# Two margins of 32 bytes ahead of tiles that TensorE reads

## Chip, cores and metric

The kernel runs on one core of one Trainium2 chip. The metric is the device time of one launch in microseconds; the time given for a kernel is the median of its runs.

## What is computed

One transformer block in float32 on x of 4 x 1024 x 512. The modulation vectors come from silu(c) times wmod; ga and gb are clamped away from zero. Attention has 16 heads of 32, with rotary positions and a causal mask; the MLP has an inner width of 2048.

```python
mod = (_silu(L0_c) @ L0_wmod).reshape(L0_c.shape[0], 6, 1, -1)
sa, ca, ga, sb, cb, gb = (mod[:, 0], mod[:, 1], mod[:, 2], mod[:, 3], mod[:, 4], mod[:, 5])
ga = (2 * (ga >= 0) - 1) * jnp.maximum(jnp.abs(ga), 0.25)
gb = (2 * (gb >= 0) - 1) * jnp.maximum(jnp.abs(gb), 0.25)
h = _layernorm(x, axis=-1) * (1 + ca) + sa
x = x + ga * _L0_attn_ref(h, L0_attn_Wq, L0_attn_Wk, L0_attn_Wv, L0_attn_Wo)
h = _layernorm(x, axis=-1) * (1 + cb) + sb
x = x + gb * _L0_ffn_ref(h, L0_ffn_w_gate_up, L0_ffn_w_down)
```

with `_L0_ffn_ref` being silu(h Wg) * (h Wu) times Wdown.

## The kernel before

The four stages follow each other, each a block in which five engines run their own list and wait on semaphores: `project` (q, k, v), `attend`, `merge` (output projection, second layer norm) and `mlp`. Every large product is made of three matmuls (PASSES): a float32 operand is split into a high part, copied by ACT into float32r, and a low part, the difference, made by DVE or POOL; hi x hi, hi x lo and lo x hi are summed in PSUM. A matmul has a moving tile (up to 512 columns) and a stationary tile (128 columns), the weights, loaded by an instruction of their own which the page calls PEld.

`project` goes over 8 tiles of 512 rows (4 batches, u = 0 and 1). For each tile PE makes 8 rotary products in 4 pairs (L570: the moving tile is h, the stationary one w) and 4 value products (L582: the moving tile is w, the stationary one h), 12 matmuls each, and between them the transposes of the next tile (L560, from xn). DVE multiplies with cos and sin (L366 to L369), POOL rotates (L444, L445), ACT makes r_hi (L492), which first waits for the store that frees the buffer, POOL makes r_lo (L450), and SP stores both (L302). ACT copies the values out (L499). Tiles 0 to 5 are in a loop. Ahead of tile 6 PE makes the remaining modulations (L634); when their gates are stored, SP issues the 12 loads of the first group's q and k (`stage_terms`, L168), and only then the stores of tiles 6 and 7. In tile 7 the score products of the attention's first group (L115) stand between the matmuls; when its last pair is done, SP issues the second group's 12 loads ahead of the last store.

`attend` goes over 16 groups of 4 heads; PE alternates score products for the coming group (L115) with those of the running one (L890). The four groups of a batch keep their q and k in tiles called top, second, third and attend (qs3, ks3).

`mlp` goes over 8 tiles of 512 rows, and for each over 8 chunks of 256 inner columns: gate-up (L1482, 48 matmuls a chunk: the moving tile is feed_hh or feed_hl, the stationary one the gate-up weights), then the down projection of the chunk before (L1578, 24 matmuls: moving wd, stationary hid). The weights of chunks 0 and 1 lie in `feed_first_gu`, those of chunks 2 to 7 in `mlp_wg`. Gate-up of chunks 0 and 1 stands together, then they alternate with the down projection; at a tile's end two down projections stand together.

Where a tile starts follows from the order of allocation. A tile begins at the next multiple of 32 bytes in its partition, on the left going up from 16,512 (modc) and, for the feed tiles (side="right"), on the right going down from 229,344, which is 32 above a multiple of 64. Nearly all tiles are multiples of 64 bytes long. In `project` three tiles of 16 bytes each (neg_half, eps, warm) take 32 bytes apiece, so that what follows them starts 32 off. The starts of the tiles that PE reads, by their remainder to 64 bytes:

| matmul | moving tile | stationary tile |
|---|---|---|
| project L570 | h (154,016 and up): 32 | w (60,480 to 109,632): 0 |
| project L582 | w: 0 | h: 32 |
| project L560 | ident: 0 | xn: 32 |
| project L634 | slots: 0 | c_act: 32 |
| attend L890, L115 | q or k: 0 | k or q: 0 |
| merge L667 | wo (60,480): 0 | ct (76,864): 0 |
| mlp L1482, chunks 0 and 1 | feed_hh, feed_hl (204,768 to 221,152): 32 | feed_first_gu (172,000 and up): 32 |
| mlp L1482, chunks 2 to 7 | feed_hh, feed_hl: 32 | mlp_wg (16,768 to 115,072): 0 |
| mlp L1578 | wd (115,072 and up): 0 | hid (145,792 and up): 0 |

By their remainder to 128, top starts at 0 and second, third and attend at 64; w, wo and ct at 64; mlp_wg, wd and hid at 0; the feed tiles at 96. All slices that matmuls take from these tiles begin at multiples of 512 bytes in them. third_q begins at 93,248, the attend tiles at 126,144 and 142,528.

Of the kernel before, what the change touches and what calls it, by code (L numbers as in the profile page):

```python
# [24 lines left out]
P = 128  # L25
# [9 lines left out]
SUB = TILE // P  # L35
# [26 lines left out]
class RowMaxima:  # L62
# [10 lines left out]
    def __init__(self, nc, ctx):  # L73
        def sb(name, shape, dt=F32):
            return ctx.enter_context(nc.sbuf_tensor(f"top_{name}", shape, dt))

        def sem(name):
            return ctx.enter_context(nc.semaphore(f"top_{name}"))

        self.nc = nc  # L80

        with nc.sbuf_tensor("slots", [P, 4, KT, D], F32) as slots:
            self.slots = slots
        self.q, self.k = sb("q", [P, HG, S], F32R), sb("k", [P, HG, S], F32R)
        self.ident = sb("ident", [P, P])
        self.ident_r = sb("ident_r", [P, P], F32R)
        self.mask_r = sb("mask_r", [P, P], F32R)
        self.maxima = sb("maxima", [P, HG, self.QT])
        self.first = sb("first", [P, HG, self.QT // 2])
        self.m_hi, self.m_lo = sb("hi", [HG * self.QT, P], F32R), sb("lo", [HG * self.QT, P], F32R)  # L90

        self.v_out, self.v_stored = sb("v_out", [P, SUB, D]), sem("v_stored")
        self.V_STORED = 4 * DMA * (NT + 1)

        operands = [self.ROWS + 2, HG, S]
        with nc.sbuf_tensor("second_q", operands, F32R) as self.second_q, nc.sbuf_tensor("second_k", operands, F32R) as self.second_k:
            self.second_staged = sem("second_staged")
        self.const_done = sem("const_done")
        self.unit_done, self.unit_read, self.merged = sem("unit_done"), sem("unit_read"), sem("merged")
        self.m_hi_done, self.m_stored = sem("hi_done"), sem("stored")  # L100
# [70 lines left out]
def project(nc, top, x, wqkv, cT, wmod, cos, sin, ident_d, mask_d, q_d, k_d, v_d, gates, modc):  # L171
# [12 lines left out]
    with ExitStack() as ctx:  # L184
        def sb(name, shape, dt=F32):
            return ctx.enter_context(nc.sbuf_tensor(f"project_{name}", shape, dt))
# [7 lines left out]
        mask_in = sb("mask_in", [P, P])  # L194
        cos_sb, sin_sb = sb("cos_sb", [P, 2, TILE]), sb("sin_sb", [P, 2, TILE])
        half_p = sb("neg_half", [P, SUB])
        eps, warm = sb("eps", [P, SUB]), sb("warm", [P, SUB])

        QUAD = P // KT
        c_in, c_act = sb("c_in", [P, KT, B]), sb("c_act", [P, KT, QUAD])  # L200
# [1187 lines left out]
class Feed:  # L1388
# [14 lines left out]
    def __init__(self, nc, ctx, h_d, w_guT, w_downT):  # L1403
        def sb(name, shape, dt=F32):
            return ctx.enter_context(nc.sbuf_tensor(f"feed_{name}", shape, dt, side="right"))

        def sem(name):
            return ctx.enter_context(nc.semaphore(f"feed_{name}"))

        self.nc = nc  # L1410
        self.h_t = h_d.rearrange("(t p) (i c) -> t i p c", p=P, i=self.HI)
        self.w_guT, self.wd_t = w_guT, w_downT.rearrange("(n c p) d -> n p c d", c=self.CHUNK, p=P)
        self.buf = [sb(f"raw{i}", [P, self.ITEM]) for i in range(2)]
        self.h = [sb(f"h{part}", [P, KT, TILE], F32R) for part in "hl"]
        self.first_gu = [sb(f"first_gu_{part}", [P, self.CHUNKS, 2, KT, self.CHUNK * P], F32R) for part in "hl"]

        self.x1, self.h_stored = sb("x1", [P, SUB, D]), sem("h_stored")
        self.raw_in = [sem(f"raw_in{i}") for i in range(2)]
        self.hi_done, self.lo_done = sem("item_hi"), sem("item_lo")
        self.down_done, self.gu_done = sem("down"), sem("gu")  # L1420
# [272 lines left out]
def block_program(nc, x, wqT, wkT, wvT, woT, w_guT, w_downT, cT, wmod, cos, sin, ident, mask, out):  # L1693
    def scratch(name, shape):
        return nc.dram_tensor(name, shape, F32).ap()

    q_d = [scratch(f"q_{part}", [B * D, S]) for part in ("hi", "lo")]
    k_d = [scratch(f"k_{part}", [B * D, S]) for part in ("hi", "lo")]
    v_d = scratch("v", [B * 2 * S, D // 2])
    ctx_d = scratch("ctx", [B * D, S])  # L1700
    h_d = scratch("h", [NT * P, KT * TILE])
    x1_d = scratch("x1", [T, D])
    gates = scratch("gates", [B, 2, D])
    with nc.sbuf_tensor("modc", [P, 4, B, KT], F32) as modc, ExitStack() as feed_ctx:
        with ExitStack() as ctx:
            top = RowMaxima(nc, ctx)
            project(nc, top, x, (wqT, wkT, wvT), cT, wmod, cos, sin, ident, mask, q_d, k_d, v_d, gates, modc)
            to_come = ForMerge(nc, ctx, top)
            with nc.psum_tensor("gu0", [P, 2, TILE], F32) as gate_up0, nc.psum_tensor("gu1", [P, 2, TILE], F32) as gate_up1:
                gu = [gate_up0, gate_up1]  # L1710
            attend(nc, top, to_come, x, woT, gates, q_d, k_d, v_d, ctx_d)
            feed = Feed(nc, feed_ctx, h_d, w_guT, w_downT)
            merge(nc, top, to_come, gu, feed, x, ctx_d, x1_d, h_d, modc)
        mlp(nc, gu, feed, gates, x1_d, out)
# [32 lines left out]
```

## Time and profile before

| | |
|---|---|
| runs | 2226.37, 2220.38, 2219.87 us |
| median | 2220.38 us |
| span of the profiled execution, first to last instruction | 2216.6 us |
| PE busy | 2110.6 us (95%), 11060 matmuls |
| DVE, POOL, ACT busy | 45%, 34%, 32% |

The profile is of one execution. Its span leaves out what lies before the first and after the last instruction, so it is read against the median with the difference of 3.8 us in mind. Each row gives an engine, a line, what is written from what, the count, and times; matmuls overlap, so the time that a matmul takes of PE in a row of them is the distance between starts, not its duration.

### The profile page before, as it was taken

How to read it: one execution, taken by the hardware profiler on the slowest of the kernel's cores; microseconds unless marked ns; L12 is line 12 of the kernel's file. 1: busy time of each engine (PE TensorE's matmuls, PEld its weight loads, DVE VectorE, ACT ScalarE, POOL GpSimd, SP SyncE). 2: the span in 40 equal slices, each digit the busy share in tenths (PEclk: the TensorE clock that was granted, in tenths of full speed). 3: DMA queues.
4: the chain of work that ended last, by engine and by line, in shares of the span. 5: the costliest groups of instructions: out<-in, count | busy, mean ns of one | idle time of the engine just before them, and what ended most of it. 6: DMA issues, size and time to landing. Idle time of an engine off the chain costs nothing. (4 is left out here: it accounts for less than half of the span.)

```text
span 2216.6 us, 30979 instructions
## 1 busy us (share of the span) xinstructions
PE 2110.6 (95%) x11060; PEld 1539.3 (69%) x11060; DVE 996.8 (45%) x1571; ACT 713.7 (32%) x1312; POOL 760.7 (34%) x473
## 2 busy tenths in 40 slices
PE   6999986799999999998879999999999999999998
PEld 5888864355555555546768888888888888888886
DVE  7575654577777777756961221212212121121211
ACT  2222212455655555572213222212212222222211
POOL 4565542244433434455644321211212111121211
PEclk9999997899999999999999999999999999999999
DMA  7545649977868768223773220211212012120210
GB/s 279 198 160 181 149 162 163 127 106 104 112 105 115 107 99 117 70 91 139 260 251 114 76 91 29 90 38 47 71 38 90 28 58 70 39 89 28 90 38 19
DMA packets 127510, 234.82 MB, mean 106 GB/s; under 512 B 9616, under 2 KB 43696, under 8 KB 126384
## 3 DMA queue, kind: packets, MB, share of 16 engines
q1 hardware_dynamic: 120944, 222.98, 42.0%
q10 hardware_dynamic: 6464, 10.52, 1.4%
q8 instruction: 59, 0.97, 0.2%
q14 instruction: 43, 0.35, 0.1%
HBM read 157.43 MB, written 75.51 MB: 105 GB/s over the span
## 5 line engine op out<-in xcount | busy, mean ns | idle before, releaser
L1643 DVE TENSOR_TENSOR mlp_hid<-gu,mlp_sg 128x512 f32<-128x512 f32 x128 | 88.3, 691 | 793.6 <-ACT mlp_sg L1608 793.6
L1047 ACT ACTIVATE attend_probs<-attend_trans 128x512 f32<-128x512 f32 (+3 forms) x768 | 335.8, 492 | 284.0 <-PE attend_trans L890 281.1
L1608 ACT ACTIVATE mlp_sg<-gu 128x512 f32<-128x512 f32 x128 | 76.3, 598 | 587.1 <-PE gu L1482 573.7
L130 DVE TENSOR_REDUCE top_maxima<-attend_score 128x1 f32<-128x384 f32 (+3 forms) x330 | 196.4, 632 | 106.1 <-PE attend_score L121 105.9
L1482 PE MATMUL gu<-feed_hh,mlp_wg_l 128*128 128x512 f32 x768 | 211.0, 396 | 0.0
L1482 PE MATMUL gu<-feed_hl,mlp_wg_h 128*128 128x512 f32 x768 | 210.5, 395 | 0.0
L1482 PE MATMUL gu<-feed_hh,mlp_wg_h 128*128 128x512 f32 x768 | 210.1, 395 | 0.0
L1476 POOL TENSOR_TENSOR mlp_wd1l<-feed_raw,mlp_wd1h 128x1024 fp32r<-128x1024 f32 x32 | 76.9, 2402 | 315.9 <-ACT mlp_wd1h L1467 314.8
L1089 POOL TENSOR_SCALAR_AFFINE_SELECT attend_probs<-attend_probs 128x512 f32<-128x512 f32 x128 | 81.5, 637 | 293.3 <-ACT attend_probs L1047 293.3
L130 DVE TENSOR_REDUCE top_first<-attend_score 128x1 f32<-128x512 f32 x240 | 155.3, 684 | 34.5 <-PE attend_score L115 33.9
L1482 PEld LDWEIGHTS gu<-feed_hl,mlp_wg_h 128*128 128x128 f32 x768 | 144.3, 188 | 35.7
L1482 PEld LDWEIGHTS gu<-feed_hh,mlp_wg_l 128*128 128x128 f32 x768 | 144.2, 188 | 34.8
L1482 PEld LDWEIGHTS gu<-feed_hh,mlp_wg_h 128*128 128x128 f32 x768 | 144.2, 188 | 34.4
L1476 POOL TENSOR_TENSOR mlp_wd0l<-feed_raw,mlp_wd0h 128x1024 fp32r<-128x1024 f32 x32 | 76.9, 2402 | 264.2 <-ACT mlp_wd0h L1467 264.2
L906 PE MATMUL attend_acc<-attend_probs,attend_vs 128*32 128x512 f32 (+3 forms) x1536 | 165.3, 503 | 1.1 <-POOL attend_probs L1089 0.7
L1679 POOL TENSOR_TENSOR feed_x<-feed_x,mlp_y 128x512 f32<-128x512 f32 x32 | 40.5, 1288 | 232.4 <-DVE mlp_y L1655 232.4
L1110 POOL TENSOR_TENSOR top_v_out<-attend_probs 128x2048 f32<-128x2048 f32 x16 | 73.5, 4594 | 94.9 <-ACT attend_probs L1047 94.9
L1578 PE MATMUL down<-mlp_wd0l,mlp_hid0h 128*128 128x512 f32 x256 | 100.2, 391 | 0.0
L1578 PE MATMUL down<-mlp_wd1l,mlp_hid1h 128*128 128x512 f32 x256 | 100.1, 391 | 0.0
L1578 PE MATMUL down<-mlp_wd1h,mlp_hid1h 128*128 128x512 f32 x256 | 100.0, 391 | 0.0
L1578 PE MATMUL down<-mlp_wd0h,mlp_hid0h 128*128 128x512 f32 x256 | 100.0, 391 | 0.0
L1578 PE MATMUL down<-mlp_wd0h,mlp_hid0l 128*128 128x512 f32 x256 | 99.7, 389 | 0.0
(191 smaller groups left out, 3968.2 us busy)
## 6 DMA issues: line engine op xcount, KB each, us to landing
feed_raw<-w_downT SPq DMA_DIRECT2D x63, 512.0 KB, 3.6
project_xt<-x SPq DMA_DIRECT2D x8, 1024.0 KB, 5.8
q_hi<-project_r_hi SPq DMA_DIRECT2D x16, 512.0 KB, 2.8
q_lo<-project_r_lo SPq DMA_DIRECT2D x16, 512.0 KB, 3.7
k_hi<-project_r_hi SPq DMA_DIRECT2D x16, 512.0 KB, 2.8
k_lo<-project_r_lo SPq DMA_DIRECT2D x16, 512.0 KB, 3.7
v<-top_v_out SPq DMA_DIRECT2D x32, 256.0 KB, 3.9
attend_vs<-v SPq DMA_DIRECT2D x16, 512.0 KB, 23.6
```

Source lines behind the costliest of these rows:

```text
L130: self.nc.vector.reduce_max(to, scored, AX.X).then_inc(self.unit_read, 1)
L906: last = nc.tensor.matmul(acc[i * DK:(i + 1) * DK, 0, off:], vs[g][:, j, i * DK:(i + 1) * DK], probs[s % BUFS][:, i, off:], start=j == 0, ...
L1047: nc.scalar.activation(probs[s % BUFS][:, i, off:], trans[:, (s * HG + i) % RING, off:], ACT.Exp, scale=SCALE).then_inc(exp_done, 1)
L1089: nc.gpsimd.affine_select(block_, block_, [[0, HG], [1, P]], ALU.is_ge, 0.0, base=0, channel_multiplier=-1).then_inc(masked, 1)
L1110: nc.gpsimd.tensor_tensor(total[:], so_far[:], probs[s % BUFS][:], ALU.add).then_inc(added, 1)
L1476: compute.tensor_tensor(lo, self.buf[slot][:], raw(hi), ALU.subtract).then_inc(self.lo_done, 1)
L1482: last = self.nc.tensor.matmul(to, w[ws][:, at, side, k, m * P:(m + 1) * P], self.h[hs][:, k], start=(step == 0), stop=(step == 3 * KT - 1))
L1578: last = nc.tensor.matmul(down[:, s], hid_s[n % 2][hs][:, m, s * P:(s + 1) * P], wd[n % 2][ws][:, m], start=(n == 0 and m == 0 and one == ...
L1608: nc.scalar.activation(sg[m][:], gu[m][:, 0], ACT.Silu).then_inc(sg_done, 1)
L1643: nc.vector.tensor_tensor(hid[m][:], gu[m][:, 1], sg[m][:], ALU.mult).then_inc(hid_done, 1)
L1679: nc.gpsimd.tensor_tensor(x1[:, s], x1[:, s], y[s % 2][:], ALU.add).then_inc(x2_done, 1)
```

## The change

Two tiles of 32 bytes that nothing uses are allocated: one behind `warm` in `project`, one on the right ahead of the feed tiles.

```diff
@@ -194,7 +194,7 @@
         half_p = sb("neg_half", [P, SUB])
-        eps, warm = sb("eps", [P, SUB]), sb("warm", [P, SUB])
+        eps, warm, _ = sb("eps", [P, SUB]), sb("warm", [P, SUB]), sb("margin", [P, 8])
 
         QUAD = P // KT
@@ -1408,6 +1408,7 @@
         self.nc = nc
+        sb("margin", [P, 8])
         self.h_t = h_d.rearrange("(t p) (i c) -> t i p c", p=P, i=self.HI)
```

In `project` all tiles from c_in to r_lo start 32 bytes higher, among them c_act, xn and the four h, which then begin at multiples of 64 (and h at 64 of 128, as w does). On the right all feed tiles start 32 bytes lower: raw, hh, hl, first_gu and x1 begin at multiples of 64 (hh, hl and first_gu at 64 of 128). No other tile moves, and no instruction is added, removed or moved.

## Rows read from the trace of the kernel before

**Rows 1.** The page's head and part 1: busy time, share, instructions.

```profile
span 2216.6 us, 30979 instructions
...
PE 2110.6 (95%) x11060; PEld 1539.3 (69%) x11060; DVE 996.8 (45%) x1571; ACT 713.7 (32%) x1312; POOL 760.7 (34%) x473
```

**Rows 2.** The page's part 4: the chain that ended last, by line.

```profile
PE gu L1482 32%; PE down L1578 16%; POOL feed_x L1679 0%; POOLq L1492 0%; DVE mlp_hid L1643 0%; DVE mlp_y L1655 0%; ACT mlp_sg L1608 0%; PEldq L1596 0%; PEldq L1595 0%; DVEq L1642 0%; POOLq L1678 0%
```

**Rows 3.** Stretches: us, busy (count) by engine, granted clock, DMA; in the MLP.

```profile
1200.00:1400.00 200.00, 200.00 (x867) 162.46 (x866) 37.05 (x54) 48.39 (x68) 48.26 (x22) 1.00 0.20 65
```

**Rows 4.** Stretches, in the projection stage.

```profile
100.00:135.00 35.00, 35.00 (x160) 28.40 (x159) 22.78 (x36) 9.05 (x12) 21.46 (x14) 1.00 0.51 180
```

**Rows 5.** The chain in order of time: start, us, what; 1256 to 1330.

```profile
1267.20 10.92 PE down L1578 x48
1278.12 21.82 PE gu L1482 x96
...
1305.41 11.21 PE gu L1482 x48
```

**Rows 6.** The same over the whole span: first and last of 48 such pieces.

```profile
1172.52 11.21 PE gu L1482 x48
...
2186.28 11.21 PE gu L1482 x48
```

**Rows 7.** PE in order of time: start, us, what; projection stage, tile 0.

```profile
49.65 1.10 PE L570 MATMUL pair<-project_h0l,project_wkh 128*128 128x512 f32 x4
...
53.39 1.09 PE L570 MATMUL pair<-project_h0h,project_wkl 128*128 128x512 f32 x4
54.32 1.10 PE L582 MATMUL v_ps<-project_wvh,project_h0h 128*128 128x512 f32 x4
...
60.88 1.10 PE L582 MATMUL v_ps<-project_wvl,project_h0h 128*128 128x512 f32 x4
```

**Rows 8.** Groups by shape on PE: count, busy us, mean ns of one, idle.

```profile
L1482 PE MATMUL gu<-feed_hl,mlp_wg_h 128*128 128x512 f32 x768 | 210.5, 395 | 0.0
...
L1578 PE MATMUL down<-mlp_wd0l,mlp_hid0h 128*128 128x512 f32 x256 | 100.2, 391 | 0.0
...
L1482 PE MATMUL gu<-feed_hh,feed_first_gu_l 128*128 128x512 f32 x256 | 68.5, 389 | 0.0
...
L582 PE MATMUL v_ps<-project_wvh,project_h1l 128*128 128x512 f32 x64 | 17.6, 397 | 0.0
```

**Rows 9.** PE in order of time, the attention stage, three groups.

```profile
591.82 0.40 PE L890 MATMUL attend_trans<-second_q,second_k 98*128 98x512 f32 x1
...
592.52 0.39 PE L115 MATMUL attend_score<-third_k,third_q 96*128 96x512 f32 x1
...
631.21 0.40 PE L890 MATMUL attend_trans<-third_q,third_k 98*128 98x512 f32 x1
...
631.90 0.39 PE L115 MATMUL attend_score<-attend_ks,attend_qs 96*128 96x512 f32 x1
...
670.42 0.39 PE L890 MATMUL attend_trans<-attend_qs,attend_ks 98*128 98x512 f32 x1
...
671.12 0.40 PE L115 MATMUL attend_score<-top_k,top_q 96*128 96x512 f32 x1
```

**Rows 10.** PE in order of time, tile 6 of the projections.

```profile
284.94 2.07 PE L582 MATMUL v_ps<-project_wvh,project_h0h 128*128 128x512 f32 x4 [7.72 <-ACT top_v_out L499]
```

**Rows 11.** Waits of ACT, 200 to 420 us: total, times, longest.

```profile
ACT project_r_hi L492 <- DMA q_lo<-project_r_lo: 11.9, 1, 11.9
```

**Rows 12.** SP's queue in order of time, from 250 us.

```profile
253.48 1.78 SPq L168 DMA_DIRECT2D top_q<-q_hi  x4
```

**Rows 13.** PE in order of time, the attention's first matmul.

```profile
362.20 2.69 PE L890 MATMUL attend_trans<-top_q,top_k 98*128 98x512 f32 x5 [19.29 <-DVE attend_ones L969]
```

**Rows 14.** The page's part 6, DMA issues: count, size, us to landing.

```profile
q_hi<-project_r_hi SPq DMA_DIRECT2D x16, 512.0 KB, 2.8
q_lo<-project_r_lo SPq DMA_DIRECT2D x16, 512.0 KB, 3.7
```

## The prediction

> **What bounds the kernel now.** I read the head of the page first, then the chain of work that ended last, then the groups of matmuls by shape, the order of time on PE, and the waits. The head says that PE is busy 95% of 2216.6 us [rows 1]. The chain says what that means: almost half of the span is one unbroken row of PE work, gate-up (L1482) 32% and down projection (L1578) 16% [rows 2]. In this MLP part, from about 1150 us to the end, PE fills 200.00 of 200 us at a granted clock of 1.00, while DVE, ACT and POOL fill at most 48.4 [rows 3]. In the projection stage (29 to 243 us) it is the same: PE 35.00 of 35 us, DVE 22.8, POOL 21.5 [rows 4]. So in both places time changes only if a matmul changes its time, and the question is whether the start of a tile does that.
>
> The trace of before holds the answer to most of it, because it has the same matmul (128 rows, 128 columns of weights, 512 columns of moving tile) with all mixtures of starts. The pieces of the chain show it [rows 5]. A down projection (both tiles at 0 of 64) takes 10.92 us for 48: 227.5 ns each. Gate-up of chunks 0 and 1 (feed_h at 32, first_gu at 32) takes 21.82 us for 96: 227.3 ns. Gate-up of chunks 2 to 7 (feed_h at 32, wg at 0) takes 11.21 us for 48: 233.5 ns, in the first such piece and the last, and there are 48 of them [rows 5, 6]. In the projections one tile is at 0 and one at 32: seven runs of four L582 begin from 54.32 to 60.88 us, 234.3 ns each, and four runs of L570 from 49.65 to 53.39, 233.8 ns [rows 7]. The durations by shape say it again: 389 to 391 ns where both starts are alike, 395 to 397 where they differ [rows 8]. So it isn't a start at 32 that is dear; two tiles at 32 cost what two at 0 cost. Dear is a moving tile and a stationary tile with different starts within 64 bytes, by some 6.2 ns. Which of the two is at 32 makes no difference (L570 moves the one at 32, L582 loads it as weights).
>
> **The change, part by part.** No instruction is added; two margins of 32 bytes move tiles. The sum is made against the profiled execution (span 2216.6 us), which lies 3.8 us under the median of the runs, 2220.4; I take the same 3.8 for after.
>
> Margin on the right: the feed tiles go from 32 to 0 of 64. Gate-up of chunks 2 to 7 then has both tiles at 0: 48 pieces times (11.21 - 10.91) us, the 10.91 being half of 21.82, give 14.4 us (13.9 to 14.9 by the rounding of the pieces) [rows 5, 6]. Chunks 0 and 1 go from 32 and 32 to 0 and 0, as in the down projection: nothing. All of the 14.4 lies on the chain; nothing else in these 1000 us is filled beyond a quarter of the time [rows 3], so no other engine is late next.
>
> One thing the trace doesn't show at this shape: after the change feed_h starts at 64 of 128 and wg at 0 of 128, and in every cheap pair of before the two starts are alike in 128 too. The nearest rows are the attention's alternating L890 and L115, each with 512 columns, whose tiles all start at 0 of 64. Three starts in a row take 0.69 us where third and attend tiles alternate (alike in 128), 0.70 where second and third do (alike), 0.70 where attend and top do (64 apart) [rows 9]. So 64 apart costs between 0 and 3.3 ns a matmul, 0 to 7.6 us over 2304. I take 0, because one of the two alike pairs takes just as long as the pair 64 apart; the 7.6 goes into the range. A gain beyond the 14.4 has no row for it: no pair of this shape takes less than 227 ns.
>
> Margin in the middle: xn, h and what follows in the projection stage go to 0 of 64. A tile of 512 rows has 96 matmuls of L570 and 48 of L582; with 227.3 for 233.8 and 234.3 that is 96 x 6.5 + 48 x 7.0 ns = 0.96 us [rows 5, 7]. Tiles 0 to 5 have PE as their bound: 5.7 us. It falls to 0 only if DVE or POOL set the pace of this stage, and they have 12 us free in 35 [rows 4]. Tile 6 gives nothing: at 284.94 PE has waited 7.72 us for ACT's v_out [rows 10]; on ACT that copy stands behind r_hi, which waits 11.9 us for the store of r_lo [rows 11]; and that store is queued behind the twelve loads of q and k that SP began at 253.48 [rows 12]. The loads begin when PE has made the modulations, so they come earlier by what tiles 0 to 5 gain, but they don't get shorter; PE only waits longer, about 8.4 us. In the last tile PE is the bound until the final pair at 325 us, between small waits for DVE; 96 matmuls would give 0.6 us, I take half, 0.3. After that the stage ends with transfers (PE idle 19.29 us until 362.20) [rows 13], and these follow the last pair. Transposes (L560) and L634 start dear and get alike, but L560 is 128 columns wide, and its price in front of unlike starts can't be read off; I take 0, at most 0.3 us.
>
> DVE, ACT, POOL and the transfers also get other starts. All of their work in the stretches above lies beside PE with a third of the time free, so it costs nothing while this cover holds. Uncovered are the stores of r in the two waits; the only measure at hand is the spread of equal stores, 2.8 and 3.7 us [rows 14], so I put plus or minus 0.9 us into the range and 0 into the sum.
>
> Sum: 14.4 + 5.7 + 0.3 = 20.4 us; 2220.4 - 20.4 = 2200.0 us.
>
> **The rivals.** First, 64 apart is dearer than alike. For it: the pair 64 apart takes 0.70, the cheapest alike pair 0.69 [rows 9]. At 3.3 ns the gain falls by 7.6 us: 2207.6 us. Had 64 apart the same price as 32, gate-up would gain nothing and only the projections 6.0 us: 2214.4 us.
>
> Second, nothing changes: unlike starts only go along with the true cause, and the dear pairs are dear because their tiles lie far from each other in the partition. For it: wg (16,768 to 115,072) and feed_h (above 204,768) lie far apart, as do w (below 109,632) and h (above 154,016), while wd and hid, wo and ct, first_gu and feed_h are near neighbours. Against it: the attention's third_q and attend_qs lie on the two sides of the gap too, and they alternate fastest of all [rows 9]. By this rival it stays at 2220.4 us. Beside it stands a rule of the Trainium skill. In "TensorE: Matmul & The Clock Gate", Part 2, step by step, it says of the weights: "Loading the next tile's weights doesn't steal SBUF read bandwidth from the running matmul." By that rule the start of one tile couldn't matter to the other, and the time would stay; the trace disagrees as far as 233.5 against 227.3 ns goes, at equal shape and clock. "SBUF — State Buffer", under Door 1, gives lines of 16 bytes, of which 32 is already a whole number: by that, too, nothing would change.
>
> Third, slower: 64 apart is worse than 32 apart, in proportion to the distance. Then gate-up of chunks 2 to 7 takes 227.3 + 2 x 6.2 = 239.7 ns, 2304 of them 14.3 us more than now, the projections give 6.0 back: 2228.7 us. It decides from 236.1 ns a matmul on (2304 x 2.6 ns = 6.0 us). Against it: no 64-apart row of the attention comes near [rows 9].
>
> **How the numbers follow.** Full gain 0.66; part of it lost to 64 apart 0.16; only the projections 0.05; nothing 0.09; slower 0.04. A measurement of this kernel can tell about 0.3% (6.7 us) from no change, so the first two are faster, the next two within: faster 0.82, same 0.14, slower 0.04. The full gain's own range is 2198 to 2204 (13.9 to 14.9, the projections 3 to 6.3, stores 0.9); with the partial case and a little for the runs, 2197 to 2211.
>
> **What would show it.** In after, the gate-up pieces of 48 should read 10.9 us and L1482 with wg 389 to 391 ns; L570 and L582 the same; the wait for v_out should grow from 7.7 to some 8.4 us, and the attention and the down projection stay as they are. If wg pieces stay at 11.2 while L570 gets cheaper, 64 apart is as bad as 32. If both stay, the starts were not the cause. If PE in the projection stage shows new waits, another engine has become the bound there.

## The result, and the profile after

The changed kernel takes 2212.04 us, the median of 11 runs from 2204.75 to 2217.53; the kernel before 2220.26 us (11 runs from 2212.50 to 2226.37). The ratio is 0.9956 with a 95% interval of 0.994 to 0.9972: 0.44% faster, 0.28 to 0.6%, or by the medians 8.2 us of the 20.4 that were forecast. The profiled execution of after took 2209.18 us, its span is 2207.4 us against 2216.6 [rows 1], a difference of 9.2.

The head of the page of after and its chain look like those of before [rows 1, 2]. PE is 8.4 us less busy with the same 11060 matmuls, and the chain has the same members; no new wait has joined it.

```profile
span 2207.4 us, 30979 instructions
...
PE 2102.2 (95%) x11060; PEld 1541.3 (70%) x11060; DVE 996.1 (45%) x1571; ACT 713.8 (32%) x1312; POOL 762.3 (35%) x473
...
PE gu L1483 31%; PE down L1579 16%; POOL feed_x L1680 0%; POOLq L1493 0%; DVE mlp_hid L1644 0%; DVE mlp_y L1656 0%; ACT mlp_sg L1609 0%; PEldq L1597 0%; PEldq L1596 0%; DVEq L1643 0%; POOLq L1679 0%
```

(Behind the second margin every line number is one higher than in before.) The chain of after in order of time has the pieces that the forecast named [rows 5, 6]; the columns are start, us, what. The first line is chunk 1 of the first tile, not one of the 48 pieces with wg.

```profile
1155.06 12.75 PE gu L1483 x48
...
1173.26 11.00 PE gu L1483 x48
...
1250.24 5.49 PE down L1579 x24
1255.73 11.00 PE gu L1483 x48
1266.73 10.93 PE down L1579 x48
1277.66 21.80 PE gu L1483 x96
1299.46 5.45 PE down L1579 x24
1304.91 11.00 PE gu L1483 x48
```

A gate-up piece with wg takes 11.00 us, 229.2 ns a matmul: cheaper than the 11.21 of before, but short of the 10.9 that was forecast. The pieces of chunks 0 and 1 (21.82 to 21.80) and of the down projection (10.92 to 10.93) stayed. 48 pieces times 0.21 us are 10.1 us. That is also what the later part of the MLP shows as a whole: from the first such piece to the end of the span it is 2216.6 - 1172.52 = 1044.1 us in before [rows 1, 6] and 2207.4 - 1173.26 = 1034.1 in after.

In the projections the stretch of 35 us and PE's order of time show almost nothing gained [rows 4, 7].

```profile
100.00:135.00 35.00, 35.00 (x161) 28.55 (x160) 22.76 (x36) 9.06 (x12) 21.49 (x15) 1.00 0.51 180
1148.00:1158.00 10.00, 7.66 (x38) 6.24 (x39) 5.71 (x9) 4.14 (x6) 0.80 (x1) 0.92 0.59 197
1158.00:1168.00 10.00, 10.00 (x42) 8.20 (x41) 0.57 (x1) 2.83 (x5) 7.39 (x4) 0.91 0.64 202
```

```profile
50.47 1.10 PE L570 MATMUL pair<-project_h0l,project_wkh 128*128 128x512 f32 x4
...
54.20 1.09 PE L570 MATMUL pair<-project_h0h,project_wkl 128*128 128x512 f32 x4
55.12 1.08 PE L582 MATMUL v_ps<-project_wvh,project_h0h 128*128 128x512 f32 x4
...
60.70 1.10 PE L582 MATMUL v_ps<-project_wvh,project_h0h 128*128 128x512 f32 x4
...
101.52 1.09 PE L570 MATMUL pair<-project_h0h,project_wqh 128*128 128x512 f32 x4
...
136.77 1.09 PE L570 MATMUL pair<-project_h1h,project_wqh 128*128 128x512 f32 x4
```

PE is still full, 35.00 of 35 us, and fits in 161 matmuls for 160; DVE and POOL are as busy as they were, so no other engine has become the bound. Six runs of four L582 go from 55.12 to 60.70 us: 232.5 ns a matmul, where 234.3 were measured and 227.3 forecast. Four runs of L570 take 3.73 us, 233.1 ns. From one tile to the next it is 136.77 - 101.52 = 35.25 us (the same two lines of before start at 100.95 and 136.34: 35.39).

The second and third line of the stretches show something else. At the MLP's start PE idles for 2.12 us on mlp_hid, in before as in after. Behind that wait the granted clock of after falls: the two stretches of 10 us read 0.92 and 0.91, and from 1156.5 to 1160 us it is 0.53, near the lower of the two levels of 2.4 and 1.2 GHz. Before's trace has 1.00 in the same stretches. The first piece behind the wait, 48 matmuls of chunk 1, takes 12.75 us there, and 11.17 in before. This is a matter of the execution and not of the margins: the tiles of chunk 1 are alike in both kernels, and with the same right margin the second experiment has 11.16 in this piece. It hides 1.6 us of the gain in this one trace.

### The profile page after: what moved, and what is told of

Same layout as the page of the kernel before. It is cut to its first block and busy times, and to the rows that moved or that the text cites. A ratio compares the mean times of both kernels' runs of the same rounds, so it can differ in the third digit from the quotient of the medians.

```text
span 2207.4 us, 30979 instructions
## 1 busy us (share of the span) xinstructions
PE 2102.2 (95%) x11060; PEld 1541.3 (70%) x11060; DVE 996.1 (45%) x1571; ACT 713.8 (32%) x1312; POOL 762.3 (35%) x473
## 5 line engine op out<-in xcount | busy, mean ns | idle before, releaser
L1579 PE MATMUL down<-mlp_wd1h,mlp_hid1l 128*128 128x512 f32 x256 | 100.0, 391 | 0.0
```

The costliest lines, as they stand in the source:

```text
L1579: last = nc.tensor.matmul(down[:, s], hid_s[n % 2][hs][:, m, s * P:(s + 1) * P], wd[n % 2][ws][:, m], start=(n == 0 and m == 0 and one == ...
```

## The experiments

In what follows "distance" is the start of the moving tile less the start of the tile whose weights are loaded for the next matmul, modulo 256 bytes. In before it is 96 for gate-up with wg and for L570, and 160 for L582; in after 64 for gate-up with wg and 128 for both projections. It is 0 for chunks 0 and 1, the down projection and the output projection in both kernels. The margins are widened or left out in the two places of the change, and nothing else is touched unless the diff shows it. The diffs stand against the changed kernel; the last two show only what is added to the first experiment.

**Alike to 512 bytes.** Both margins are chosen so that moving and stationary tiles of gate-up and of the projections begin at the same remainder to 512.

```diff
-        eps, warm, _ = sb("eps", [P, SUB]), sb("warm", [P, SUB]), sb("margin", [P, 8])
+        eps, warm, _ = sb("eps", [P, SUB]), sb("warm", [P, SUB]), sb("margin", [P, 40])
...
-        sb("margin", [P, 8])
+        sb("margin", [P, 24])
```

> Edit: the margin on the right is 96 bytes, the one in the projections 160, so that moving and stationary tiles of the gate-up and of the projections start alike not only to 64 or 128 bytes but to 512 (a row of 128 columns of weights). Theory A (the price of a matmul follows the distance of the two starts within 512 bytes, and only a distance of 0 is free): gate-up pieces of 48 with wg at 10.9 us (11.21 before, 11.00 after the change), the distance from one 512-row tile of the projections to the next 34.4 us (35.39 before, 35.24 after), profiled span about 2197 us. Theory B (alike within 128 is enough for PE; the projections stay dear because of what the other engines and the transfers do beside them): gate-up pieces at 10.9, but the projections at 35.2, span about 2202. Theory C (the starts set nothing by a rule; what is seen is a beat that falls one way or the other): gate-up anywhere from 10.9 to 11.2, the projections at 35.2 to 35.4.

The median is 2196.75 us (6 runs, 2191.73 to 2200.43) against 2220.3 of the kernel before; the ratio is 0.9906 [0.9876, 0.9936]. The chain, and PE's order of time in tile 0, of this run:

```profile
1242.77 5.44 PE down L1579 x24
1248.21 10.88 PE gu L1483 x48
1259.09 10.88 PE down L1579 x48
1269.97 21.76 PE gu L1483 x96
...
1297.17 10.88 PE gu L1483 x48
```

```profile
49.98 1.07 PE L570 MATMUL pair<-project_h0l,project_wkh 128*128 128x512 f32 x4
...
53.60 1.07 PE L570 MATMUL pair<-project_h0h,project_wkl 128*128 128x512 f32 x4
54.51 1.07 PE L582 MATMUL v_ps<-project_wvh,project_h0h 128*128 128x512 f32 x4
...
59.95 1.07 PE L582 MATMUL v_ps<-project_wvh,project_h0h 128*128 128x512 f32 x4
```

These matmuls take 226.7 ns each (10.88 us for 48; 5.44 us for the 24 L582 from 54.51), in tiles that have moved by at most 160 bytes and so lie as far apart in the partition as before. So the starts are the cause and the distance across the partition is not; theory A is borne out, B and C fall. A tile of the projections takes 34.43 us, which is the 0.96 less than 35.39 that the forecast had summed. The down projection gets cheaper too, 10.92 to 10.88 and, in its pieces of 24, 5.48 to 5.44, though its own tiles did not move; the last experiment says why. A piece of 24 in before:

```profile
1299.93 5.48 PE down L1578 x24
```

**The right margin alone.**

```diff
-        eps, warm, _ = sb("eps", [P, SUB]), sb("warm", [P, SUB]), sb("margin", [P, 8])
+        eps, warm = sb("eps", [P, SUB]), sb("warm", [P, SUB])
```

> Edit: only the margin of 32 bytes on the right. All theories: gate-up pieces of 48 with wg at 11.00 us as after the change (48 x 0.21 = 10 us less than before), the projections as before at 35.39 us a tile. If the part in the middle gave nothing, the time is that of the change, some 2212 us and a span near 2207; if the middle gave the 0.14 us a tile that the profile shows, the span is some 0.9 us longer.

2211.0 us (12 runs, 2202.98 to 2215.3), ratio 0.9959 [0.9941, 0.9977]; after has 0.9956. Gate-up pieces take 11.00 us, as in after, and a tile of the projections 35.39 us, as in before. The margin in the middle brings nothing that the times can tell (0.14 us a tile in the traces); what after gained comes from the margin on the right. The chain of this run:

```profile
1177.56 11.00 PE gu L1483 x48
```

**Distance 256 modulo 512.** Is the unit 512 or 256?

```diff
-        eps, warm, _ = sb("eps", [P, SUB]), sb("warm", [P, SUB]), sb("margin", [P, 8])
+        eps, warm, _ = sb("eps", [P, SUB]), sb("warm", [P, SUB]), sb("margin", [P, 104])
...
-        sb("margin", [P, 8])
+        sb("margin", [P, 88])
```

> Edit: margins of 352 bytes on the right and 416 in the projections, which puts moving and stationary tiles 256 apart within 512 in both places. Theory A with 512 as the unit: dear, gate-up pieces of 48 at 11.0 to 11.2 us, projections at 35.2 us a tile or more. The same theory with 256 as the unit: gate-up pieces at 10.9 and projections at 34.4. Theory B: gate-up pieces at 10.9 (alike within 128), projections at 35.2.

One execution: 2191.58 us. The chain of this run:

```profile
1164.36 10.88 PE gu L1483 x48
```

As cheap as alike to 512, and a tile of the projections takes 34.49 us; the unit is 256 bytes.

**Distance 128.**

```diff
-        eps, warm, _ = sb("eps", [P, SUB]), sb("warm", [P, SUB]), sb("margin", [P, 8])
+        eps, warm, _ = sb("eps", [P, SUB]), sb("warm", [P, SUB]), sb("margin", [P, 72])
...
-        sb("margin", [P, 8])
+        sb("margin", [P, 56])
```

> Edit: margins of 224 bytes on the right and 288 in the projections: gate-up then has its moving tile 128 below the stationary one within 512 (as the projections' L570 has after the change), and the projections have h 128 above w (after the change: 128 below). Theory A: gate-up pieces of 48 dear, near 11.2 us (233 ns a matmul, as L570 after the change), projections at 35.2 us a tile. Theory B: gate-up pieces at 10.9 us, since alike within 128, projections at 35.2.

One execution: 2212.17 us. The chain of this run:

```profile
1169.16 11.19 PE gu L1483 x48
```

Gate-up at 233.2 ns is as dear as in before, with both tiles alike to 128: that is not enough, and B falls once more. The unit is 256 and no smaller one.

**Distance 32 (L582: 224), and distance 192 (L570: 64).** Does the price grow with the distance, and does its direction count?

```diff
-        eps, warm, _ = sb("eps", [P, SUB]), sb("warm", [P, SUB]), sb("margin", [P, 8])
+        eps, warm, _ = sb("eps", [P, SUB]), sb("warm", [P, SUB]), sb("margin", [P, 48])
...
-        sb("margin", [P, 8])
+        sb("margin", [P, 16])
```

> Edit: margins of 64 bytes on the right and 192 in the projections. Counted as start of the moving tile less start of the next stationary tile, within 256 bytes, gate-up with wg and L570 are then at 32, L582 at 224. So far 0 gave 226.7 ns a matmul (e1, e3), 64 gave 229.2 (after), 96 gave 233.6 (before), 128 gave 233.2 (e4). Theory A (the price grows with the distance round a circle of 256 bytes): 32 between 226.7 and 229.2, gate-up pieces of 48 at 10.88 to 11.00 us, and 224 the same as 32, L582 near 228 ns. Theory D (any distance that isn't a whole number of 64 bytes is dear, besides): 32 at 233 ns, pieces at 11.2, and L582 too.

```diff
-        eps, warm, _ = sb("eps", [P, SUB]), sb("warm", [P, SUB]), sb("margin", [P, 8])
+        eps, warm, _ = sb("eps", [P, SUB]), sb("warm", [P, SUB]), sb("margin", [P, 56])
...
-        sb("margin", [P, 8])
+        sb("margin", [P, 40])
```

> Edit: margins of 160 bytes on the right and 224 in the projections. Gate-up with wg and L582 are then at 192, L570 at 64. Theory A, the same in both directions: 192 costs what 64 does, gate-up pieces of 48 at 11.00 us, L582 and L570 at 229.2 ns, a projection tile at 34.8 us. Theory E (the direction counts): gate-up pieces at 192 near 10.9 or near 11.2 us while L570 at 64 stays at 229.

One execution each, 2214.97 and 2213.44 us. The chain of the first of these runs, then the chain of the second, and the second's PE in order of time:

```profile
1170.00 11.20 PE gu L1483 x48
```

```profile
1169.52 11.20 PE gu L1483 x48
```

```profile
50.30 1.08 PE L570 MATMUL pair<-project_h0h,project_wkl 128*128 128x512 f32 x4
...
53.97 1.09 PE L582 MATMUL v_ps<-project_wvh,project_h0h 128*128 128x512 f32 x4
...
60.50 0.86 PE L582 MATMUL v_ps<-project_wvl,project_h0h 128*128 128x512 f32 x3
```

32 is as dear as 96 (11.20 us, 233.3 ns), and L582 at 224 is no cheaper (233.3): the price does not grow with the distance, as theory A had it. 192, which is 64 the other way round, is as dear, while 64 is cheaper, in gate-up (after, 229.2 ns) and also here in L570, sixteen of which take 53.97 - 50.30 = 3.67 us, 229.4 ns (230.8 over all tiles), next to L582 at 192 with 233.3. So the direction counts (theory E): of all distances other than 0 that were run, only a moving tile that starts 64 bytes above the next weights gets below 232 ns.

**Alike to 256 everywhere.** The first experiment, and the attention's tiles made alike as well.

```diff
         self.V_STORED = 4 * DMA * (NT + 1)
+        sb("margin", [P, 16])
...
-        ones = sb("ones", [P, DK])
+        ones, _ = sb("ones", [P, DK]), sb("margin", [P, 32])
```

> Edit: margins of 96 bytes on the right and 160 in the projections as in e1, and besides 64 bytes behind v_out and 128 behind the attention's ones, so that top, second, third and attend too start alike within 256 (before at 128, 64, 64 and 192). Theory A: the three starts in a row of L890 and L115 take 0.68 us (0.69 to 0.70 before), and some 740 matmuls of 512 columns gain up to 6.5 ns each, 4.8 us: attention 644 us instead of 649, time near 2192 us. Rival: in the attention the semaphores of ACT's and DVE's work set the pace: the starts in a row fall to 0.68, but the stage takes as long as before, time near 2197 us as e1.

2193.46 us (6 runs, 2189.41 to 2200.52), ratio 0.9884 [0.986, 0.9907]; the interval overlaps that of the first experiment, so these margins show no gain of their own. Groups by shape in after, where the attention's tiles lie as in before, then in this run (count, busy us, mean ns, idle):

```profile
L890 PE MATMUL attend_trans<-attend_qs,attend_ks 98*128 98x512 f32 x96 | 38.0, 426 | 0.1
...
L890 PE MATMUL attend_trans<-third_q,third_k 98*128 98x512 f32 x96 | 37.3, 412 | 0.4 <-ACT attend_probs L1047 0.4
```

```profile
L891 PE MATMUL attend_trans<-attend_qs,attend_ks 98*128 98x512 f32 x96 | 38.0, 426 | 0.1
...
L891 PE MATMUL attend_trans<-third_q,third_k 98*128 98x512 f32 x96 | 37.4, 413 | 0.1
```

The durations are the same to a nanosecond, but durations overlap. The distances between the starts, worked out from the single starts of the alternating products of 512 columns (those without a wait, under 260 ns), do not fall either: means of 233.6 (L890 to L115) and 233.8 ns (L115 to L890) in before, 234.1 and 235.6 in this run. So in the attention alike starts do not bring the 226.7 ns, and theory A fails there. From the first L890 of a group to that of the next it is 39.0 to 39.8 us in before and 39.1 to 39.6 here, where no transfer is waited for. Why is open; no run took it apart. These matmuls differ from the others in rows (98 and 96 instead of 128), in that two products of different shape alternate, and in the waits on semaphores between them.

**Which matmul pays.** In the first experiment's layout wg_l alone is moved by 128 bytes. A product's 12 matmuls load eight times wg_h, then four times wg_l; the eighth still computes with alike wg_h, but the weights loaded beside it are already wg_l's.

```diff
-        feed.wg = [sb(f"wg_{part}", [P, NC - feed.CHUNKS, 2, KT, CHUNK * P], F32R) for part in "hl"]
+        feed.wg = [sb("wg_h", [P, NC - feed.CHUNKS, 2, KT, CHUNK * P], F32R)]
+        sb("margin", [P, 32])
+        feed.wg.append(sb("wg_l", [P, NC - feed.CHUNKS, 2, KT, CHUNK * P], F32R))
+        sb("margin2", [P, 32])
```

> Edit: as e1, but with 128 bytes between wg_h and wg_l (and 128 behind), so that wg_l alone is 128 away from the moving tiles. Of the 12 matmuls of a product the last four have wg_l as weights. Theory F (what counts is the stationary tile that is loaded while a matmul runs, that of the next matmul): dear are the 8th to the 11th. Theory G (what counts is the matmul's own stationary tile): dear are the 9th to the 12th. Theory H (what counts is the absolute start of the weights): dear by 4 of 12 as well, but also in any kernel whose weights start there; down and first_gu stay at 227. In all, pieces of 48 lie between 10.9 and 11.2 us, near 11.0.

One execution: 2194.31 us; gate-up pieces take 11.04 us, 230 ns. PE in order of time, one product and the next:

```profile
1438.73 1.07 PE L1483 MATMUL gu<-feed_hh,mlp_wg_h 128*128 128x512 f32 x4
1439.64 1.08 PE L1483 MATMUL gu<-feed_hl,mlp_wg_h 128*128 128x512 f32 x4
1440.55 1.10 PE L1483 MATMUL gu<-feed_hh,mlp_wg_l 128*128 128x512 f32 x4
1441.48 1.07 PE L1483 MATMUL gu<-feed_hh,mlp_wg_h 128*128 128x512 f32 x4
1442.40 1.08 PE L1483 MATMUL gu<-feed_hl,mlp_wg_h 128*128 128x512 f32 x4
```

Worked out from the single starts of all 192 products, the distances from one start to the next have these medians: 227 ns behind the second to the seventh matmul, 232 behind the eighth, then 241, 233 and 231, and 232 behind the twelfth. Behind the first it is 231 where a product follows a product, and 227 where it follows a down projection. So the delay begins with the eighth matmul, whose own weights are alike and beside which the first unlike weights are loaded: it belongs to the pair of the running matmul's moving tile and the next matmul's weights (theory F). The absolute start of the weights (theory H) is not it: wg_l begins at 0 of 256 here, and so does first_gu in the run at distance 128, where chunks 0 and 1 take 226.8 ns. The delay ends late: the twelfth matmul, beside which wg_h is loaded again, and the one after it still pay. How late depends on what went before: behind gate-up with wg the distances of the down projection are back at 227 ns from the ninth matmul on in before, and from the eleventh on in after (means over the single starts). So 24 matmuls of it take 5.49 us in after behind the unlike gate-up and 5.45 behind chunks 0 and 1; in the first experiment it is 5.44. In before it is 5.48 behind either: the last matmul of chunks 0 and 1 runs beside the load of hid, with a distance of 96 there.

The prices together, in ns a matmul of 128 rows, 128 columns of weights and 512 of moving tile at a granted clock of 1.00 (means over the starts in the traces, without those that waited; the rows 32, 192 and 224, and 128 for gate-up, come from one execution each):

| distance | gate-up with wg | projections |
|---|---|---|
| 0 | 226.7 (first, third, seventh run) | 226.7 to 227.7 |
| 32 | 233.4 | 233.4 |
| 64 | 229.2 (after) | 230.8 (L570, sixth run) |
| 96 | 233.6 (before) | 233.3 (L570, before) |
| 128 | 233.2 | 232.2 to 232.8 |
| 160 | - | 234.3 (L582, before) |
| 192 | 233.3 | 233.1 (L582) |
| 224 | - | 233.3 |

Gate-up of chunks 0 and 1, at distance 0 in every run, stayed at 226.7 to 227.3 ns while its tiles began at 0, 64, 128, 160, 192 or 224 of 256: where a tile begins by itself does not matter.

## Why the prediction missed

**Where the work is bound: right.** PE was full in both stages and stayed so, and each ns of a matmul went into the time. DVE, POOL, ACT and the transfers never became the bound, not even at a 34.43 us tile, where PE still fills its 35 us with more matmuls (160 in before, 161 in after). In the first experiment it reads:

```profile
65.00:100.00 35.00, 35.00 (x164) 29.19 (x163) 22.91 (x36) 9.17 (x12) 22.64 (x17) 1.00 0.51 181
```

**That the relative start is the cause: right.** "Nothing changes" falls with the first experiment. So does, for this kernel, the rule weighed in the forecast: the Trainium skill, "TensorE: Matmul & The Clock Gate", Part 2, step by step, has the next tile's weight load take no read bandwidth from the running matmul. The trace differs, with 233.3 ns at distance 192 against 226.7 at 0, at equal shape and clock, and the eighth matmul pays for the load beside it. That two reads of the partition get into each other's way is the obvious picture; what happens in the memory was not seen.

**That 64 bytes is the unit: wrong, and this is the step that failed.** The forecast counted two starts as alike when they agree in 64. The unit is 256. Every cheap pair of the trace of before agrees in 256 as well, so these rows could not tell 64, 128 and 256 apart; the text saw this for 64 against 128 only, and did not ask it of 256. For the one doubt that it had it took the price of 64 apart from the attention's rows [rows 9]. They were the nearest rows in columns, but the seventh experiment shows that the attention gets no cheaper at alike starts: the third and attend tiles, taken as alike there, are 128 apart modulo 256, and their 0.69 us means neither thing. Only the differences between these rows were used. Three starts in 0.69 or 0.70 us are 230 to 233 ns a matmul, the level of the dear pairs, in tiles that all start at 0 of 64; that was a doubt to price, though not a proof, as the attention stays there at 0 of 256 too.

**The terms of the sum.** Gate-up was put at 14.4 us and gave 10.1, because 64 apart costs 229.2 ns and not 227.3; that it saved so much is owed to 64 being the one favoured distance. The projections were put at 5.7 us for tiles 0 to 5 and gave 6 x 0.14 = 0.8, because the two tiles end up 128 apart, where a matmul costs 232 to 233 ns. In that term the forecast had no doubt of the starts, short of "nothing changes": both tiles are at 64 of 128, and alike in 128 was taken for alike. The last tile's 0.3 can't be told from the spread. 10.1 + 0.8 less the 1.6 of the MLP's start is 9.3, and the two spans differ by 9.2. That it closes so well is partly luck: other stretches, too, move by up to a microsecond or so between executions (the same matmul of tile 0 starts at 49.65 us in before and at 50.47 in after).

**The rivals.** Nearest is "64 apart is dearer than alike" with 2207.6 us: its 3.3 ns are 2.5 in the end (229.2 against 226.7; 1.9 against the 227.3 that it started from), but it too gave the projections in full, and so it is 4.4 us short of the 2212.04. The next, with nothing from gate-up, had the two stages the wrong way round: it is gate-up that gained. The slower rival, a price in proportion to the distance, falls with 32, 96 and 128 at one price. The time lies 1.0 us above the upper end of the range, which counted on at least 3 us from the projections in every case that filled it. "Faster by over 0.3%" came about with 0.44%, though the interval begins at 0.28.

**What should have been seen.** The gate-up pieces read 11.00 and not 10.9, L570 and L582 hardly moved, and the wait for v_out is 8.0 us where some 8.4 was forecast and 7.7 was [rows 10]. PE's waits of after, 200 to 420 us (total, times, longest):

```profile
PE attend_trans L890 <- DVE attend_ones L969: 17.8, 1, 17.8
...
PE v_ps L582 <- ACT top_v_out L499: 8.0, 1, 8.0
```

With the gain of the first experiment, 0.96 a tile, this wait is 7.1, 8.3 in the seventh and 6.7 in the eighth, whose projections gain as much. It moves by a microsecond and more from execution to execution, as the attention's first wait does (17.8, and 19.3 in before [rows 13]), and can't carry that step, so the step stays unsettled.

The forecast's sum is reached once the tiles agree in 256: in the first experiment the span is 2192.1 us, 24.5 below before's, where the sum said 20.4. By the pieces it is 48 x 0.33 = 15.8 us of gate-up, 6 x 0.96 = 5.8 of the projections and 2.2 of the down projection, 23.8 in all: the further gain is the down projection's after-effect and the alike pairs' 226.7 in place of 227.3.

## What to carry to other kernels

Where PE is full and each matmul loads new weights (shown here for float32r, 128 rows and 512 columns; not in the attention's shapes), write down for every pair the start of the moving tile and that of the weights loaded for the next matmul, modulo 256 bytes, and allocate so that they agree. Here 256 bytes of margin in the two places instead of 64 give 0.9906, with the attention's margins 0.9884, which can't be told from it; both beat the kernel before and the change. Before pricing a rule that was read off the pairs in a trace, list all the units and conditions that those pairs share: if all of them fit a stricter rule too, the stricter rule is a rival with a chance of its own.

## What the runs showed that was not expected

- The start of a tile by itself costs nothing; the difference of two starts, modulo 256 bytes, costs 5.5 to 7.6 ns on top of 226.7 at each multiple of 32 that was run, except that 64 costs 2.5 to 4.1, while 192 costs the full price.
- The delay starts at the matmul beside which the unlike weights are loaded, and outlasts it: by two matmuls of 231 to 232 ns in the last experiment, by eight to ten in before and after.
- Behind unlike starts the distances between starts repeat in threes: 231, 232 and 238 ns in before's gate-up with wg, 232, 226 and 229 in after's, but in twos at distance 128, 229 and 237 to 238, and 233 each at distance 192 (medians over all products).
- The attention's alternating matmuls with 98 and 96 rows stay at some 234 to 236 ns from start to start also where their tiles are alike.
- At equal work the MLP's first full piece took 11.17, 12.75, 11.16 and 11.14 us in before, after, the second and the first run. The long one stands in stretches with a granted clock of 0.92 and 0.91, behind an idle time of PE that is 2.12 us in before too, and is not tied to where tiles start: this piece is chunk 1, whose tiles are alike in all four.
